# Edge work of the first stage in small pieces over more tiles, the bias added in the aggregation's steps, node features stored by groups

### Which function is being tuned?

```python
xn = _layernorm(x)                                   # 3125 nodes x 256, 53125 edges
# graph part
agg = jax.ops.segment_sum(xn[edge_dst], edge_src, num_segments=3125)
h = relu(einsum('nd,hd->nh', agg + w * xn, W1)); h = relu(h @ W2.T); h = relu(h @ W3.T)
gnn = h + xn
# linear attention, 8 heads
q = elu(xn @ Wq.T) + 1;  k, v = elu(..Wkv..) + 1, ..
mix = (q @ (k.T v)) / max(q . k.sum, 1e-6) @ Wproj.T + bproj
x = x + gnn + mix
x = x + moe(_layernorm(x))                           # top 2 of 8 experts, 256 -> 256 -> 256, with a residual
```

### What was edited?

The pieces of VectorE's edge work are split and put behind other tiles, and the steps of GpSimd and TensorE that belong to them move along. The moments of the last two groups of node features come two tiles later, and ScalarE's square roots are taken in three calls instead of two, with one on a constant ahead of them. The bias is added one tile at a time behind the widening in the aggregation. The split node features go to device memory in five transfers, four of them ahead of the aggregation's loop, instead of one at its step 12.

```diff
-            sp.wait_ge(xn_added, NT)
+            def store_z(g):
+                tiles = slice(g * J, (g + 1) * J)
+                sp.wait_ge(zparts_done, g + 1)
+                sp.dma_start(ztab.rearrange("(t p) h -> p t h", p=TP)[:, tiles, :],
+                             zparts.rearrange("p t s h -> p t (s h)")[:, tiles, :]).then_inc(ztab_stored, 16)
+
+            for g in range(G - 1):
+                store_z(g)
+            sp.wait_ge(xn_done, NT)
...
                 sp.wait_ge(adj_done, NBLK * (t + 1))
                 if t >= 2:
                     sp.wait_ge(summed, t - 1)
                 sp.dma_start_transpose(adjT[:, t % 2, :, :], adj[:, t % 2, :, :]).then_inc(turned_in[t % 2], 16)
-                if t == 12:
-                    sp.wait_ge(zparts_done, G)
-                    sp.dma_start(ztab.rearrange("(t p) h -> p t h", p=TP),
-                                 zparts.rearrange("p t s h -> p t (s h)")).then_inc(ztab_stored, 16)
+                if t == 0:
+                    store_z(G - 1)
...
-            def add_bias(g):
-                here = xb[:, g * J:(g + 1) * J, :]
-                pool.wait_ge(mix_in, 32)
-                pool.wait_ge(xn_added, (g + 1) * J)
-                nc.gpsimd.tensor_tensor(here, here, bp[:].rearrange("p (a d) -> p a d", a=1).to_broadcast([TP, J, D]),
-                                        ALU.add).then_inc(bp_added, 1)
-
...
                 keep(t)
-                if t == 9:
+                if t == 10:
...
-                if t == 12:
+                if t == 15:
...
-                    add_bias(t // J - 1)
             pool.wait_ge(qp_done, NT)
             nc.gpsimd.memset(adj[:, 1, :, TP:P], 0.0).then_inc(pad_zeroed, 1)
             split_z(G - 1)
-            add_bias(G - 1)
...
                 heads = den[:, 1, t % 2 * NH:(t % 2 + 1) * NH].rearrange("p (h a) -> p h a", a=1)
                 nc.gpsimd.tensor_copy(wide[:, t % 2, :].rearrange("p (h a) -> p h a", a=HD),
                                       heads.to_broadcast([TP, NH, HD])).then_inc(widened, 1)
-
-            pool.wait_ge(ztab_stored, 16)
+                if t == 0:
+                    pool.wait_ge(mix_in, 32)
+                    pool.wait_ge(xn_added, NT)
+                nc.gpsimd.tensor_tensor(xb[:, t, :], xb[:, t, :], bp[:], ALU.add).then_inc(bp_added, 1)
...
             act.wait_ge(eps_set, 1)
+            nc.scalar.activation(warm[:], epsc[:], ACT.Sqrt)
             act.wait_ge(stats_done, 1)
             nc.scalar.activation(std[:, 0:J], mv[:, 0:J, 1], ACT.Sqrt, bias=epsc[:]).then_inc(std_done, 1)
...
-                if t == 3:
-                    act.wait_ge(stats_done, 2)
-                    nc.scalar.activation(std[:, J:NT], mv[:, J:NT, 1], ACT.Sqrt, bias=epsc[:]).then_inc(std_done, 1)
+                if t in (1, 5):
+                    lo, hi = (J, 3 * J) if t == 1 else (3 * J, NT)
+                    act.wait_ge(stats_done, 2 if t == 1 else 3)
+                    nc.scalar.activation(std[:, lo:hi], mv[:, lo:hi, 1], ACT.Sqrt, bias=epsc[:]).then_inc(std_done, 1)
...
-            def find_starts():
-                for b in range(NB):
+            def compare_rows(second):
+                for b in range(NB)[3:] if second else range(3):
                     dve.wait_ge(rows_in[b], 16)
                     last = nc.vector.tensor_scalar(below[:, b, :], dst_rows[:, b, :], group_dst[:, b:b + 1], None,
                                                    ALU.is_lt)
-                link(last)
+                return last
+
+            def find_starts():
+                dve.wait_ge(below_done, 1)
                 link(nc.vector.tensor_reduce(ahead[:], below, AX_X, ALU.add))
...
-            def read_windows():
-                for b in range(NB):
-                    dve.wait_ge(wins_landed[b], 16)
-                link(nc.vector.tensor_tensor(
-                    value, win, group_code[:].rearrange("p (b a) -> p b a", a=1).to_broadcast([TP, NB, P]),
-                    ALU.subtract))
-                dve.sem_inc(value_done, 1)
-                link(nc.vector.tensor_scalar(inside, value, 0.0, None, ALU.is_ge))
-                flat = "p b n -> p (b n)"
-                link(nc.vector.scalar_tensor_tensor(inside.rearrange(flat), value.rearrange(flat), float(CODE),
-                                                    inside.rearrange(flat), ALU.is_lt, ALU.mult))
-                nc.vector.tensor_reduce(held[:], inside.rearrange(flat), AX_X, ALU.add).then_inc(held_done, 1)
-
-            def make_keys():
...
-                for k, (lo, hi) in enumerate(((0, 4 * TP), (4 * TP, NG))):
-                    dve.wait_ge(turned, k + 1)
...
+            def read_windows(second):
+                if not second:
+                    for b in range(NB):
+                        dve.wait_ge(wins_landed[b], 16)
+                    nc.vector.tensor_tensor(
+                        value, win, group_code[:].rearrange("p (b a) -> p b a", a=1).to_broadcast([TP, NB, P]),
+                        ALU.subtract).then_inc(value_done, 1)
+                else:
+                    dve.wait_ge(value_done, 1)
+                    flat = "p b n -> p (b n)"
+                    link(nc.vector.tensor_scalar(inside, value, 0.0, None, ALU.is_ge))
+                    link(nc.vector.scalar_tensor_tensor(inside.rearrange(flat), value.rearrange(flat), float(CODE),
+                                                        inside.rearrange(flat), ALU.is_lt, ALU.mult))
+                    nc.vector.tensor_reduce(held[:], inside.rearrange(flat), AX_X, ALU.add
+                                            ).then_inc(held_done, 1)
+
+            def make_keys(second):
+                if not second:
...
+                lo, hi = (4 * TP, NG) if second else (0, 4 * TP)
+                dve.wait_ge(turned, 2 if second else 1)
+                n = hi - lo
+                got = spare[:, 0:n]
...
+                nc.vector.tensor_scalar(keys[:, lo:hi, :], twice, unheld[:, 0:1], None, ALU.add
+                                        ).then_inc(keys_done, 1)
+                if second:
+                    dve.wait_ge(keys_done, 2)
+                    dve.wait_ge(gnn_in, 96)
...
-            moments(2 * J, 3 * J, 2 * J)
+            link(moments(2 * J, 3 * J, 2 * J))
+            dve.sem_inc(stats_done, 1)
             for t in range(NT):
-                if t == 3:
-                    shifts(J, NT, 2)
+                if t == 2:
+                    shifts(J, 3 * J, 2)
+                if t == 6:
+                    shifts(3 * J, NT, 3)
                 if t + 2 < NT:
                     normalize(t + 2)
                 keys_of(t)
                 queries(t)
-                if t == 0:
+                if t == 2:
                     moments(3 * J, 4 * J, 3 * J)
-                if t == 1:
+                if t == 3:
                     link(moments(4 * J, NT, 4 * J))
                     dve.sem_inc(stats_done, 1)
-                if t == 3:
+                if t == 4:
...
                     finish_codes()
-                if t == 7:
+                if t == 8:
                     find_rows()
-                if t == 10:
+                if t in (11, 12):
+                    last = compare_rows(t == 12)
+                    if t == 12:
+                        last.then_inc(below_done, 1)
+                if t == 13:
                     find_starts()
-                if t == 13:
-                    read_windows()
-                if t == 15:
-                    make_keys()
-                    dve.wait_ge(keys_done, 2)
-                    dve.wait_ge(gnn_in, 96)
-                    nc.vector.tensor_scalar(wident[:], ident[0:TP, 0:TP], wself[:, 0:1], None, ALU.mult
-                                            ).then_inc(wident_done, 1)
-                if t == 17:
+                if t in (16, 17):
+                    read_windows(t == 17)
+                if t in (18, 19):
+                    make_keys(t == 19)
+                if t == 20:
                     key_onehots(0)
-                if t == 18:
+                if t == 21:
                     local_onehots(0)
-                if t == 20:
+                if t == 22:
                     key_onehots(1)
-                if t == 22:
+                if t == 23:
                     local_onehots(1)
...
-            dve.wait_ge(bp_added, G)
...
             def mix_add(t):
                 dve.wait_ge(mix_ready, t + 1)
+                dve.wait_ge(bp_added, t + 1)
                 nc.vector.tensor_tensor(xb[:, t, :], xb[:, t, :], mix_ps[0:TP, 0:D], ALU.add
                                         ).then_inc(mix_added, 1)
...
-                if t == 6:
+                if t == 7:
...
-                if t == 14:
+                if t == 17:
...
-                if t == 15:
+                if t == 18:
...
+                if t == 19:
                     pe.wait_ge(keys_done, 1)
```

(69 more changed lines are left out.)

### Where does the old version spend its time?

One profiled execution on the slowest core, in us unless ns is written; L12 is line 12 of the kernel. 1 busy time (PEld: TensorE's weight loads), 2 busy tenths in 40 slices (PEclk: granted clock), 3 DMA queues, 4 the chain that ended last, 5 costly groups with the idle time before them and its releaser, 6 DMA issues.

```text
span 548.8 us, 10070 instructions
## 1 busy us (share of the span) xinstructions
PE 454.5 (83%) x3270; PEld 353.6 (64%) x3270; DVE 335.5 (61%) x875; ACT 268.6 (49%) x616; POOL 226.4 (41%) x238
## 2 busy tenths in 40 slices
PE   2799596797899999859999838984079999999993
PEld 1688475686466655526555527874069899999992
DVE  3655756845566677717775165775328788766661
ACT  1375342354577776527777155671034444444440
POOL 4123882737200000000000000677757774487785
PEclk9899888898599999969999885555569999999997
DMA  9605210900546665575676400233656654267762
GB/s 214 151 2 159 73 25 0 306 4 1 119 110 131 121 121 128 122 140 120 122 130 134 96 2 1 62 90 93 161 146 178 173 166 125 78 111 123 117 98 27
DMA packets 122430, 58.72 MB, mean 107 GB/s; under 512 B 95777, under 2 KB 119565, under 8 KB 122378
## 3 DMA queue, kind: packets, MB, share of 16 engines
q1 hardware_dynamic: 107242, 42.29, 33.2%
q0 software_dynamic: 13744, 14.39, 12.6%
q10 hardware_dynamic: 1392, 1.39, 1.0%
HBM read 19.14 MB, written 20.34 MB: 72 GB/s over the span
## 4 chain that ended last, share of the span: by engine, by line
PE 54%; DMA 12%; POOL 11%; issue 8%; DVE 8%; ACT 4%; SPq 2%; POOLq 0%; DVEq 0%; ACTq 0%
PE bank L1226 11%; PE bank L1215 8%; DMA region_a<-region_a 6%; POOL out L560 6%; PE bank L1413 6%; PE bank L1424 5%; PE bank L1257 4%; POOL xs L542 3%; PE bank L1151 3%; DMA rows<-in_x 2%; PE bank L1358 2%; PE bank L1161 2%; PE bank L1164 2%; PE bank L1347 2%; PE bank L1402 2%
## 5 line engine op out<-in xcount | busy, mean ns | idle before, releaser
L624 ACT CAST region_a<-bank 128x500 bf16<-128x500 f32 (+1 forms) x175 | 112.0, 667 | 61.3 <-PE bank L1215 46.5
L1226 PE MATMUL bank<-region_a,region_z 125*64 125x500 bf16 (+1 forms) x525 | 74.6, 382 | 11.5 <-DMA region_a<-region_a 11.5
L542 POOL DMA_INDIRECT xs<-rows,slot_i x50 | 60.3, 1206 | 55.8 <-issue 51.6
L520 POOL COPY wide<-den 125x256 f32<-125x256 f32 x25 | 13.1, 525 | 155.1 <-DVE den L912 155.1
L1215 PEld LDWEIGHTS bank<-region_a 128*128 128x128 bf16 x625 | 42.9, 105 | 48.4 <-issue 31.8
L1215 PE MATMUL bank<-region_a 128*128 128x125 bf16 x625 | 67.8, 230 | 4.5 <-ACT region_a L624 2.0
L1413 PE MATMUL bank<-region_a,region_c 128*128 128x128 f32 x512 | 70.0, 280 | 0.2
L1424 PE MATMUL bank<-region_c,region_a 128*128 128x256 f32 x256 | 65.7, 379 | 0.0
L1413 PEld LDWEIGHTS bank<-region_a,region_c 128*128 128x128 f32 x512 | 63.9, 196 | 1.2 <-issue 0.8
L560 POOL DMA_INDIRECT out<-region_a x32 | 52.1, 1627 | 15.5 <-issue 12.8
L1086 DVE COPY region_c<-region_w 128x1026 f32 x64 | 46.2, 721 | 20.1 <-issue 20.1
(11 more groups left out here) (214 smaller groups left out, 810.6 us busy)
## 6 DMA issues: line engine op xcount, KB each, us to landing
region_a<-xs SPq DMA_DIRECT2D x64, 130.5 KB, 2.6
region_w<-in_w SPq DMA_DIRECT2D x4, 1024.0 KB, 8.8
rows<-in_x SPq DMA_DIRECT2D x5, 560.0 KB
xs<-null SPq DMA_DIRECT2D x2, 913.5 KB, 8.3
xs<-null SPq DMA_DIRECT2D x12, 130.5 KB, 2.8
ztab<-region_z SPq DMA_DIRECT2D x1, 1171.9 KB
out<-region_a POOLq DMA_INDIRECT x64
xs<-rows,slot_i POOLq DMA_INDIRECT x50, 3.9
```

The lines of the kernel that those rows point to most:

```text
L542: nc.gpsimd.indirect_dma_start(xs, bass.IndirectOffsetOnAxis(slot_i[:, t, r2:r2 + 1], 0), rows[:, t, :], None).then_inc(sent[r2], 16)
L624: nc.scalar.copy(to, chunk_ps[n % 2][:, 0:w * TP].rearrange("p (c t u) -> p c t u", c=w, t=NT)).then_inc(adj_done, 1)
L1226: last = nc.tensor.matmul(block_out(b), zparts[:, t, part, :], adjT[0:TP, t % 2, lo:hi, 0:TP], start=False, stop=False, skip_group_check=True)
```

### What were the times without the change?

| What | Value |
|---|---|
| median of three runs (lowest to highest) | 547.89 us (546.22 to 548.82) |
| profiled execution: its own time, its span | 550.5 us, 548.8 us |
| busy over the span: PE, DVE, ACT, POOL | 83%, 61%, 49%, 41% |
| 13 to 62 us of the span, in the first stage: PE, DVE, POOL busy | 45.30, 29.25, 15.78 of 49 us |
| 62 to 107 us, in the first stage | 30.49, 30.93, 28.01 of 45 us |
| 107 to 130 us, the end of the first stage | 22.35, 14.18, 11.68 of 23 us |
| 130 to 146 us, start of the aggregation | 11.66, 7.48, 9.04 of 16 us |
| 146 to 203 us, in the aggregation | 56.94, 39.01, 4.06 of 57 us |
| 203 to 248 us, in the aggregation | 35.42, 23.43, 2.00 of 45 us |
| from one tile's first transpose to the next: without a wait, right after the gap at 104 us | 3.49 us, 5.20 us |
| from one tile's attention (L1257) to the next in the aggregation: at 197.44, at 230.16 us | 6.34 us, 17.49 us |
| six matmuls of L1226 at 248.91 us | 0.83 us |
| VectorE between two tiles: L784 to L789, L794 to L802, L806 to L876 | 59.28 to 67.85, 78.50 to 84.67, 91.02 to 96.60 us |

### What did the forecast say?

TensorE was taken to set the pace in the first stage and to be busy throughout the aggregation. Savings of 14 (edge work), 5 (late moments) and 9 (store) sum to 28 us of 547.9: likeliest 520 us, range 509 to 534.

### Faster or slower?

The edit saved 5.9% of the run time.

The changed kernel takes 515.85 us (median of four runs, 513.72 to 517.46), the kernel before 547.06 us in the runs beside it: ratio 0.941, 95% interval 0.9369 to 0.9451. The profiled execution took 517.46 us, its span is 515.7 us.

A forecast was written before the change was run, and what follows sets the result against it.

The forecast's parts named there:

- the three places: First-stage edge work, 14 us saved; late moments at the first stage's start, 5 us; the store in the aggregation, 9 us.
- the largest term: First stage: shorter VectorE pieces of edge work no longer stop TensorE, about 14 us saved.
- the 5 us that pieces still too long were to give back: First stage: second half of the windows and first half of the keys still stop TensorE, 5 us lost with their clock.
- The edge term: First stage: 14 us of gaps plus 5.5 of low clock removed, less 5 given back, about 14 us saved.
- What was hidden: First stage: about 2.3 us of a long VectorE piece passes before TensorE stops, from pieces of 8.4 and 6.2 us.
- The second half of the windows: First stage: a piece of edge work still too long after the change, 4.9 us unless its 3.22 us row shrinks.
- The slow tiles behind the gaps: First stage: low clock after each gap makes the next tile take near 5.2 us; 5.5 us counted in the edge saving.
- The start: First stage, tile 3: later moments save 5 us, less about 1 for a table load, early warm-up hiding about 1: 5 us.
- The store: Aggregation: the store of all features delays a transpose, one iteration takes 17.5 instead of 6.2 us; 11 lost, 9 saved.
- the last fifth: Aggregation: the part of the store not moved ahead of it, which may cost 2 us.
- The way to slower: Eight pieces each stop TensorE 2 us plus 2 of low clock, stores and bias adds slow the aggregation: about 556 us; slower 0.04.

### Why the prediction came out as it did

The forecast was 520 us from 547.9, a gain of 28; measured were 515.85 us, a gain of 31.2 beside 547.06. The direction and the three places held. The reason given for the largest term was only half of it, and the 5 us that pieces still too long were to give back were mostly not lost.

**The main cause.** The largest part of the gain, 18.8 us in the traces, is edge work of the first stage that no longer stops TensorE. There TensorE waited for VectorE, for two reasons: the edge work stood in pieces too long for the two tiles that VectorE normalizes ahead of TensorE, and GpSimd's bias adds stretched VectorE's rows beside them. The changed kernel with the pieces made whole again took 524.4 us, with the bias adds back in the first stage 523.7 us, with both 531.3 us. By the ratios to the kernel before, measured beside each, these give back 7.3, 7.2 and 16.7 us of 32.3, each good to some 4 us. In their traces the last tile of the first stage comes 11.4, 5.0 and 12.6 us later than in the changed kernel, so there length weighs more than the adds, and up to 1.3 us of it are a wait for gathered rows. The single store of the node features amid the aggregation is the next part: put back alone it gives 525.8 us, 9.9 given back.

**The edge term, 14 us by shorter pieces.** The two traces gain 18.8 us between tile 12 and tile 24, so the term was too small; the step that failed is its reason. The forecast read gaps of 6.05, 3.81, 2.12 and 2.08 us as the price of a piece's length, and saw in the moved bias only work that GpSimd had room for later. But three VectorE rows in those pieces ran beside an add of 2.8 to 3.0 us for five tiles: a compare of 2.39 us, a masking row of 3.22 and a one-hot of 4.23, which need near 0.75, 0.90 and 1.79 without it. With the adds gone and the pieces whole the first two gaps were 4.30 and 1.20. That the sum of these gaps came out all the same is luck: the change took both causes away, one of them unseen. The Trainium skill's page "SBUF — State Buffer", section "SBUF: two separate sides", says that VectorE and GpSimd share a pair of ports, and that where both need it, as a VectorE instruction with two inputs in SBUF does, the one that starts first holds it to its end and the other stops. The runs agree: with adds of five tiles a 0.42 us VectorE row took 2.93 beside an add of 2.76, with adds of one tile 0.94.

**What was hidden, about 2.3 us, and 5 us given back by pieces still too long.** The first half is the time by which a piece may outlast the two tiles ahead before TensorE stops, read from a piece put at 8.4 us (8.6 by its rows) that left a gap of 6.05. It is borne out roughly: with the pieces whole, the keys' piece of 5.6 us left gaps of 0.45 and 2.12 us, as before. The give-back was too high: in the changed kernel TensorE stood idle for 1.2 us between tiles 12 and 24 and its granted clock was 1.00 (57 to 92 us). The second half of the windows had been put at 4.9 us unless one row shrank, and it shrank from 3.22 to 0.90. The slow tiles behind the gaps had been put at 5.5 us, and those behind 6.05, 3.81 and 2.08 us did take 5.44, 5.35 and 5.20 instead of 3.49; but the one behind 2.12 took 3.55, so not each gap slows the next tile. With 14.5 us of gaps and 5.5 of slow tiles removed and 1.2 left, the sum is the 18.8 us that the traces gained.

**The start, 5 us.** The traces show 5.6 us by tile 4: 1.4 from ScalarE's table load ahead of the first statistics and the rest from the later moments. Tile 12 is 4.7 us earlier, since a third square-root call and the codes around it left a gap of 1.00 us at tile 8. With the early moments and the late table load put back alone the kernel took 518.6 us: 2.4 us lost by the ratios, and 3.7 at the first attention of that trace; the runs cannot fix the size more closely.

**The store, 11 us lost before and 9 saved.** The mechanism was right: one step took 17.5 us before, 6.2 after, and 17.35 with the store put back alone. Issuing the DMA transpose behind the store took 13.96 us before and 14.05 with the store back, where the middle one of the 25 took 3.8; in the changed kernel none took over 4.53. The 2 us allowed for the last fifth appear as no wait of TensorE, but the runs do not rule them out: with the store back in one piece the first attention came 1.6 us earlier than in the changed kernel, at a granted clock of 0.70 against 0.54 from 110 to 122 us. The gain was 11.3 us in the trace, 9.9 in the runs.

**The way to slower.** The forecast named one, at 556 us: eight pieces that each stop TensorE again. It did not come about, with the 1.2 us idle between tiles 12 and 24. Its price does not follow from its terms: 32 us lost against 20 removed give 560 us, and 555 with the 5 us of the start.

**What stays open.** The parts put back sum to 16.7 + 9.9 + 2.4 = 29.0 of 32.3 us, and the rest is within the uncertainty of the sum. In the traces more is missing: with the adds and the whole pieces both back the last tile comes 12.6 us later, where the kernel before lost 18.8 between tile 12 and it. A part may be the first key one-hot, which before stood behind tile 17 beside an add (4.23 us, a gap of 2.08 and a slow tile) and met none with both back (1.79); that was not tried alone. From the last attention to the end the changed kernel's trace gave back 2.6 us. No part of the change acts there, and in the traces of the six runs that put a part back this stretch takes 234.6 to 238.5 us (235.0 before, 237.6 after), so it is no more than varies from trace to trace.

### What carries over to other kernels?

Before a long row is split, compare its duration with that of the same instruction elsewhere and look at what GpSimd does at that time: rows that took two to seven times their usual length here stood beside a GpSimd instruction, and moving that work away was worth some 7 us of 547, good to some 4. Work that has no reader for a long while, a bulk store or a bias, goes where the engines and queues it touches have nothing that others wait for. A gap on the engine that sets the pace is priced with the slow restart that may follow it: here the next tile took 5.2 to 5.4 us instead of 3.5 behind three of the four large gaps of the edge work.

### What did the runs show of the hardware?

VectorE and GpSimd held each other here, in both directions. VectorE's rows ended after the add of five tiles that they had started beside: a one-hot of two bf16 inputs took 4.23 us instead of 1.79, an fp32 row 2.93 instead of 0.42. Five GpSimd adds of one tile each took 3.64 to 5.30 us amid VectorE's work and 3.27 with VectorE idle. In the changed kernel the bias add of the first tile of the aggregation took 2.26 us beside the one-hots, those of the third and fourth, which started ahead of them, 0.64. Not every row is held: the reduction over 2125 elements kept its 2.36 to 2.37 us, with GpSimd at work beside it (before) or not (after).

ScalarE's load of the square root's table takes 1.28 us and started, before, only when the first statistics were done (8.78 us); a call on a constant ahead of the wait moved it to 2.40 us, and the first transpose came 1.4 us earlier. The timeline of ScalarE after:

```profile
2.40 1.28 ACT L579 ACT_TABLE_LOAD   x1 [2.40 <-issue]
3.69 0.20 ACT L579 ACTIVATE warm<-epsc 125x1 f32<-125x1 f32 x1
8.71 0.30 ACT L581 ACTIVATE std<-mv,epsc 125x5 f32<-125x5 f32 x1 [4.81 <-DVEq L858]
```
